# Row sizes of the small loads and the stores in a sparse graph layer on eight cores

### What is the reference?

```python
def _L0_gnn_ref(x, adjacency, W, b):          # x 8192 x 128, adjacency 8192 x 8192, f32
    a_hat = adjacency + jnp.eye(adjacency.shape[0], dtype=adjacency.dtype)
    dinv = jnp.sum(a_hat, axis=1) ** (-0.5)
    a_norm = dinv[:, None] * a_hat * dinv[None, :]
    support = x @ W.T + b
    return a_norm @ support
x = _layernorm(x + _L0_gnn_ref(x, adj, L0_gnn_W, L0_gnn_b), axis=-1)
```

### What does the change do?

W, the bias and x of the own rows come as one input, laid out on the host as 128 rows (one for each partition) of 10 x 128 values, 5 KB each, in place of three loads with rows of 512 B; they share one tile and one semaphore. The own columns are laid out so that the two blocks of one load lie side by side, 8 KB for each partition, in place of two rows of 4 KB. The output is laid out by partition, so that each store has rows of 1 KB in place of two of 512 B; the host puts it back in order. The bytes moved to and from the core stay the same.

```diff
-    own_cols = nc.dram_tensor("own_cols", [OWN, OWN], F32, kind="ExternalInput").ap()
-    x_own = nc.dram_tensor("x_own", [OWN, F], F32, kind="ExternalInput").ap()
-    w_t_in = nc.dram_tensor("w_t", [F, F], F32, kind="ExternalInput").ap()
-    b_in = nc.dram_tensor("b", [1, F], F32, kind="ExternalInput").ap()
-    out = nc.dram_tensor("out", [OWN, F], F32, kind="ExternalOutput").ap()
+    own_cols = nc.dram_tensor("own_cols", [P, OT, OWN], F32, kind="ExternalInput").ap()
+    consts = nc.dram_tensor("consts", [P, OT + 2, F], F32, kind="ExternalInput").ap()
+    out = nc.dram_tensor("out", [P, OT, F], F32, kind="ExternalOutput").ap()
...
-        base = sb("base", [P, OT, F])
+        base_w_bias = sb("base_w_bias", [P, OT + 2, F])
...
-        w_t = sb("w_t_sb", [P, F])
-        bias = sb("bias", [P, F])
...
+        base = base_w_bias[:, 0:OT]
+        w_t = base_w_bias[:, OT]
+        bias = base_w_bias[:, OT + 1]
...
                 if b == 4:
-                    sp.dma_start(w_t[:], w_t_in).then_inc(const_in, 16)
-                    sp.dma_start(bias[:], b_in.to_broadcast([P, F])).then_inc(const_in, 16)
-                    sp.dma_start(base[:], x_own.rearrange("(r p) f -> p r f", p=P)).then_inc(base_in, 16)
+                    sp.dma_start(base_w_bias[:], consts).then_inc(base_in, 16)
                 if b in OWN_LOAD:
                     n = OWN_LOAD.index(b)
-                    sp.dma_start(own_block[:, n * B:(n + 1) * B],
-                                 own_cols[n * B * P:(n + 1) * B * P].rearrange("(k p) i -> p k i", p=P))\
+                    sp.dma_start(own_block[:, n * B:(n + 1) * B], own_cols[:, n * B:(n + 1) * B])\
                       .then_inc(own_in[n], 16)
...
-                sp.dma_start(out[q * 2 * P:(q + 1) * 2 * P].rearrange("(r p) f -> p r f", p=P),
-                             base[:, 2 * q:2 * q + 2]).then_inc(stored, 16)
+                sp.dma_start(out[:, 2 * q:2 * q + 2], base[:, 2 * q:2 * q + 2]).then_inc(stored, 16)
...
-                dve.wait_ge(const_in, 32)
                 dve.wait_ge(base_in, 16)
```

More of the change, by code:

```diff
@@ L177, in build_program @@
         ps_own_sup = [ps_sup, ps_turn]
-        const_in = sem("const_in")
         base_in = sem("base_in")
@@ L940 @@
     w_t = np.ascontiguousarray(np.asarray(L0_gnn_W).T)
-    b = np.asarray(L0_gnn_b).reshape(1, F)
+    b = np.broadcast_to(np.asarray(L0_gnn_b), (P, F))
     in_maps = []
@@ L951 @@
             "own_t": np.concatenate([own_t[:lo], own_t[hi:], np.zeros((1, OWN), np.float32)]),
-            "own_cols": np.ascontiguousarray(own_t[lo:hi]),
-            "x_own": np.ascontiguousarray(x[lo:hi]),
-            "w_t": w_t,
-            "b": b,
+            "own_cols": np.ascontiguousarray(own_t[lo:hi].reshape(OT, P, OWN).swapaxes(0, 1)),
+            "consts": np.concatenate([x[lo:hi].reshape(OT, P, F).swapaxes(0, 1), w_t[:, None], b[:, None]], axis=1),
         } | {f"rest{h}": np.ascontiguousarray(parts[h]) for h in range(H)})
     res = run_bass_kernel_spmd(build_program(), in_maps, core_ids=list(range(CORES)))
-    return np.concatenate([res.results[c]["out"] for c in range(CORES)])
+    return np.concatenate([res.results[c]["out"].swapaxes(0, 1).reshape(OWN, F) for c in range(CORES)])
```

### What does the profiler show before the change?

One profiled execution on the slowest core, in us unless ns is written; L12 is line 12 of the kernel. 1 busy time (PEld: TensorE's weight loads), 2 busy tenths in 40 slices (PEclk: granted clock), 3 DMA queues, 4 the chain that ended last, 5 costly groups with the idle time before them and its releaser, 6 DMA issues.

```text
span 296.2 us, 3391 instructions; the slowest of 8 cores (284.1 to 296.2 us)
## 1 busy us (share of the span) xinstructions
PE 147.3 (50%) x875; PEld 98.9 (33%) x875; DVE 152.5 (52%) x283; ACT 139.9 (47%) x262; POOL 83.1 (28%) x104
## 2 busy tenths in 40 slices
PE   0153153647357454456737538764476425155940
PEld 0010010102113111144726538764475415045620
DVE  0131341558284869459676647744357433455451
ACT  1760564737465684143553443534347435534431
POOL 8000000000000008744362534573345441320012
PEclk9997555776857758555598597778957756555596
DMA  7999999999999937999999999999999999997202
GB/s 228 302 292 306 302 333 356 337 328 351 334 352 329 354 128 256 286 331 344 336 344 337 342 341 340 343 337 316 334 334 338 345 340 338 332 346 282 86 3 72
DMA packets 16344, 89.08 MB, mean 301 GB/s; under 512 B 2884, under 2 KB 5188, under 8 KB 6264
## 3 DMA queue, kind: packets, MB, share of 16 engines
q0 software_dynamic: 8784, 54.07, 53.8%
q1 hardware_dynamic: 7536, 34.74, 35.2%
HBM read 98.63 MB, written 0.52 MB: 335 GB/s over the span
## 4 chain that ended last, share of the span: by engine, by line
DMA 53%; issue 13%; PE 12%; SPq 9%; DVE 8%; POOL 2%; ACT 1%; DVEq 1%; POOLq 0%; ACTq 0%
DMA ring<-rest,row_at 33%; DMA ring<-own_t 19%; SPq L311 7%; PE ps_out L865 6%; PE ps_out L818 4%; DVE parts L621 2%; SPq L320 2%; DVE t_store L526 2%; PE ps_idx L860 1%; ACT junk L445 1%; POOL dinv L401 1%; POOL ring L394 1%; DVE base L569 0%; DVE base L573 0%; ACT ring L455 0%
## 5 line engine op out<-in xcount | busy, mean ns | idle before, releaser
L394 POOL DMA_INDIRECT ring<-rest,row_at x60 | 62.1, 1035 | 176.6 <-issue 114.7
L455 ACT ACTIVATE ring<-ring 128x1088 f32<-128x1088 f32 x60 | 66.5, 1109 | 69.2 <-DMA ring<-rest,row_at 66.8
L621 DVE TENSOR_REDUCE parts<-ring 128x1 f32<-128x960 f32 x60 | 68.3, 1149 | 40.4 <-DMA ring<-rest,row_at 31.4
L445 ACT ACTIVATE junk<-ring 128x1024 bf16<-128x1024 f32 x56 | 58.7, 1049 | 43.7 <-DMA ring<-own_t 43.7
L865 PE MATMUL ps_out<-support,t_store 128*128 128x128 f32 x240 | 51.1, 401 | 24.1 <-DVE support L638 24.1
L865 PEld LDWEIGHTS ps_out<-support,t_store 128*128 128x128 f32 x240 | 48.6, 309 | 26.4 <-issue 26.4
L818 PE MATMUL ps_out<-ring,hot 128*32 128x512 f32 x224 | 45.7, 959 | 0.1
L798 PE MATMUL ps_rank<-marks,before 128*128 128x4 bf16 x14 | 2.3, 164 | 51.5 <-DVE marks L491 51.3
L491 DVE TENSOR_SCALAR marks<-col_abs 128x4 bf16<-128x4 f32 x14 | 2.4, 169 | 47.1 <-ACT junk L445 47.1
L798 PEld LDWEIGHTS ps_rank<-marks,before 128*128 128x128 bf16 x14 | 1.4, 100 | 67.6 <-issue 67.6
L879 PE MATMUL ps_sup<-w_t_sb,x_t 128*128 128x128 f32 x30 | 9.3, 403 | 26.8 <-ACT x_t L462 26.8
(11 more groups left out here) (97 smaller groups left out, 131.7 us busy)
## 6 DMA issues: line engine op xcount, KB each, us to landing
ring<-own_t SPq DMA_DIRECT2D x28, 1024.0 KB, 28.8
own_block<-own_cols SPq DMA_DIRECT2D x4, 1024.0 KB, 30.9
ring<-rest,row_at POOLq DMA_INDIRECT x60
base<-x_own SPq DMA_DIRECT2D x1, 512.0 KB, 23.3
out<-base SPq DMA_DIRECT2D x4, 128.0 KB, 1.9
w_t_sb<-w_t SPq DMA_DIRECT2D x1, 64.0 KB, 16.3
bias<-b SPq DMA_DIRECT2D x1, 64.0 KB, 16.9
t_store<-own_t,row_at POOLq DMA_INDIRECT x1
```

The lines of the kernel that those rows point to most:

```text
L394: nc.gpsimd.indirect_dma_start(out=a_load(g, h), out_offset=None, in_=rest[h], in_offset=bass.IndirectOffsetOnAxis(ap=row_at[:, g:g + 1], ...
L445: nc.scalar.activation(junk[:, k % 2], c_tile(k), ACT.Abs, accum_out=col_abs[:, k:k + 1])\
L455: nc.scalar.activation(share, share, ACT.Copy, accum_out=parts[:, g, H + h:H + h + 1])\
L621: nc.vector.tensor_reduce(parts[:, g, h:h + 1], a_part(g, h)[:, 0:V_COLS], AX_X, ALU.add)\
```

### How fast was the old version?

| | |
|---|---|
| time, median of 3 runs | 299.62 us (295.79 to 300.66) |
| the profiled execution's own time | 297.91 us |
| its span, from first to last instruction, slowest core | 296.2 us |
| spans of the 8 cores | 284.1 to 296.2 us |
| mean rate of the core's transfers over the span | 301 GB/s |
| busy: TensorE, VectorE, ScalarE, GpSimd | 147.3, 152.5, 139.9, 83.1 us |
| the chain that ended last, by share | DMA 53%, issue 13%, TensorE 12%, SyncE's queue 9%, VectorE 8% |

### What was expected?

The prediction took transfers to bound the kernel through both stages. From 299.6 us it subtracted 2.0 for the small rows and 0.1 for the stores, giving 297.5 us, range 294 to 301.

### What happened to the run time?

New time over old: 0.9862, so faster.

The changed kernel takes 294.66 us (median of 15 runs, 292.17 to 296.42) against 299.5 us for the kernel before (15 runs, 295.79 to 300.82). The ratio is 0.9862, with a 95% interval of 0.9836 to 0.9889: 1.4% faster, 4.1 us by the ratio (the medians lie 4.8 us apart).

The account below looks back on a forecast made before the run.

Parts of the forecast that it names:

- I give the small rows 2 us of it: First 37 us: about 40 GB/s less over 29.6 us are 3.5 us at 341 GB/s; 2 us go to small rows.
- Bound by transfers in both stages: Both stages: DMA engines nine tenths busy or more in nearly every slice; first-stage waits run through loads of own_t.
- The own columns bring nothing: First stage: their last load is issued at 61.05 us, where transfers already run at the full 341 GB/s; no gain.
- The rival in the prediction: 8 KB rows read 32 KB apart come at 300, not 341 GB/s: 1.7 us lost, 301.3 us; no separate chance given.
- SyncE's issues are hidden: Two issues fewer on SyncE are hidden by transfers already queued; no gain counted.
- The stores: Program end: four stores land in 1.9 us, only the last ends the program; 1 KB rows may save 0.1 us.
- The second stage keeps its rate: Second stage: bytes, order and arithmetic stay, so its rate stays; no change in time.

### Why was the prediction right in its direction and wrong in its size?

The prediction forecast 297.5 us, 2.1 us less than before: 2.0 us for the small rows, 0.1 us for the stores, nothing for the own columns. The gain was 4.1 us by the ratio (0.9862, 0.9836 to 0.9889), 4.8 us between the medians, 294.66 and 299.5 us.

**The main cause.** The 512 B rows, above all the 1,024 of x, left the 16 DMA engines 8.0 us apart (mean of the cores, between the first and the last engine's share of a later load); with 5 KB rows they stay 2.5 us apart. The spread did not shrink in the 90 us to the end of the first stage, as if the split of every load over the engines were fixed, and a load is waited for until its last engine is done. The load of own_t on the chain to the second stage, the 22nd of 28, has its first engine done at 85.9 us before and 85.7 after, so the engines that were ahead gained nothing; its last engine is done at 94.0 and 88.6 us. The first gather of the second stage follows that by 16.4 us, at 110.3 and 105.0 us. That a late engine alone costs such time was shown by setting one back: 37 rows of 4 KB added to the changed kernel, all on one engine, only 0.15 MB, put the spread at 10.4 us and the time at 1.013 of the kernel before (1.002 to 1.025), some 8 us over the changed kernel, while on core 1 the other fifteen engines ended the stage as early as in the changed kernel (107 us).

**The step that failed: "I give the small rows 2 us of it".** The prediction took the cost of the small rows to be the mean rate lost in the first 37 us, and gave them 2 us of that loss without a reading for the share. In the packet records, on the mean of the 16 engines, the small rows cost 0.4 us of packet time and, before 40 us, 0.8 us of idle engines: 1.2 us by the way that the prediction named. The larger part shows some 80 us further on: where the stage ends, the engines sat idle for 4.32 us on the mean before and 1.27 us after, 3.05 us that the prediction had no term for. With the rest (0.25 us between) the sum is 4.5 us, just what the last packet moved, from 111.3 to 106.8 us. So the direction came out right for the smaller part by the reason given, and for the larger part by one that the prediction did not have. The profile before shows the idle engines in the slice with 128 GB/s between the stages, of which the prediction said nothing. A rate is a mean over the engines, and the mean hides that one of them is late.

**Bound by transfers in both stages:** right. After the change the steady part of the first stage still runs at 340 GB/s with a DMA share of 0.99, and the second at 334 GB/s and 0.98 (140 to 270 us). But what the chain waited for in the first stage was the last engine and not the mean rate.

**The own columns bring nothing:** right. Alone in 8 KB rows they gave a ratio of 1.001 (0.997 to 1.005). The rival in the prediction, that such rows 32 KB apart come slower, did not happen either.

**SyncE's issues are hidden:** right in the main. The small rows did hold SyncE up (13.20 us for four loads, 2.72 us after), and this looks like a cause. But with the three small loads issued by ScalarE, SyncE issued its first ten loads in 8.1 us and the kernel gained only 0.7% (ratio 0.993, 0.989 to 0.997), with the engines still 7.0 us apart. With 37 rows added on one engine SyncE was held up as long (13.43 us), and fifteen engines still ended the stage on time.

**The stores:** right. From the last packet of the gathers to the end it takes 13.9 us on the mean of the cores, before 14.0.

**The second stage keeps its rate:** right. Its gathers take 164.7 us from first to last packet on the mean of the cores, before 164.3, and so the gain of the first stage reached the end nearly undiminished. On core 1, which sets the time, they took 171.5 and 170.0 us in the profiled executions.

**What stays open:** why rows of 512 B set the engines apart. The records do not name the engine of a packet. In the kernel that loads all 1,280 small rows as one load, four cores came out 3.5 to 4.3 us apart and the other four 8.1 to 8.5; nothing here says why, nor what making one load of three is worth by itself (ratio 0.993, 0.988 to 0.998). That the split of a load over the engines is fixed is argued from the spread that stays, and not shown. W and the bias may have a share: with only x in 4 KB rows the spread was 4.0 us, and that kernel's first gather, at 109.0 us, was measured on a chip with slower transfers.

### What carries over to other kernels?

A stage that is bound by transfers ends with its last DMA engine: look at how the engines' share falls where it ends, and at the spread of a load's 16 increments, beside the mean rate. What a wait costs is read at a load's last increment. A load of a few hundred kilobytes in small rows (here 640 KB in rows of 512 B), early in a long stream of even loads, can set the engines apart for the rest of the stream, whether SyncE or ScalarE issues it; so can a small load whose row count does not split over the 16 engines, as the 37 rows did. Lay such an input out so that each partition's part is one run.

### What did the runs show of the hardware that was not expected?

A late engine did not catch up. The spread that came, in the kernel before, with x at 21 us (7.2 us on core 1) was still 7.7 us in the last load, which landed at 111.4 us, with 26 loads of 1 MB between them. One engine set back by 8.7 us of work (37 packets of 4 KB) cost some eight microseconds of the kernel.

The packets themselves give no warning: 512 B take 27 ns and 5 KB take 196 ns (medians), so the 1,280 small packets need 2.7 us of each engine's time (1,280 x 34 ns / 16, by the mean of 34 ns) where the 128 large ones need 2.1 us on core 1.
